# The last feed-forward of a two-layer hybrid block: order of two batches on four engines

**Trace summary.** The page is one execution under the profiler, slowest core; times in us unless marked ns, Lnnn a source line. Parts: engine busy times, 40 slices in busy tenths (PEclk is TensorE's granted clock), DMA queues, the critical chain, the costliest instruction groups (busy, mean ns, idle before and its releaser), DMA issues.

```text
span 155.6 us, 2762 instructions; the slowest of 8 cores (154.0 to 155.6 us)
## 1 busy us (share of the span) xinstructions
PE 138.6 (89%) x957; PEld 86.0 (55%) x957; DVE 106.9 (69%) x292; ACT 92.3 (59%) x221; POOL 55.4 (36%) x103
## 2 busy tenths in 40 slices
PE   6699979999999798899999986999998999889880
PEld 2264757677665464464555754676875646355320
DVE  5699876747757346668699689587997413865582
ACT  7353785769846834361575874379876784345330
POOL 7224255566627830501039952332260500130000
PEclk9999999999999999999999999699999999999998
DMA  5820000000000000000000000000000000000101
GB/s 58 252 93 0 0 4 0 2 2 6 0 0 0 4 0 0 0 4 0 0 0 2 0 0 0 4 0 0 6 0 0 4 0 0 0 0 0 40 0 34
DMA packets 1822, 2.01 MB, mean 13 GB/s; under 512 B 144, under 2 KB 1424, under 8 KB 1808
## 3 DMA queue, kind: packets, MB, share of 16 engines
q1 hardware_dynamic: 1808, 1.83, 4.6%
HBM read 1.57 MB, written 0.26 MB: 12 GB/s over the span
## 4 chain that ended last, share of the span: by engine, by line
PE 61%; DVE 20%; ACT 10%; issue 4%; POOL 2%; DVEq 0%; POOLq 0%
PE ps L419 8%; PE ps L228 7%; PE ps L368 7%; DVE rmax L576 5%; PE ps L400 5%; PE ps L381 5%; ACT probs L501 3%; PE ps L743 2%; PE ps L397 2%; PE ps L773 2%; PE ps L787 2%; PE ps L779 2%; PE ps L337 2%; POOL rstd L262 2%; ACT h L821 2%
## 5 line engine op out<-in xcount | busy, mean ns | idle before, releaser
L576 DVE TENSOR_REDUCE rmax<-ps 128x2 f32<-128x512 f32 (+1 forms) x56 | 36.4, 685 | 9.5 <-PE ps L372 4.5
L501 ACT ACTIVATE probs<-ps 128x384 f32<-128x384 f32 (+1 forms) x64 | 33.3, 542 | 16.1 <-PE ps L400 8.1
L228 PE MATMUL ps<-zeros_h 128*128 128x512 bf16 x101 | 29.9, 399 | 1.4 <-POOL zeros_h L159 1.4
L653 POOL TENSOR_TENSOR km<-qk,const_in 96x512 fp32r<-96x512 f32 (+1 forms) x14 | 17.5, 1250 | 34.9 <-DVE qk L557 22.8
L368 PE MATMUL ps<-km,qk 96*128 96x512 f32 x56 | 23.3, 461 | 2.2 <-POOL km L653 1.2
L419 PE MATMUL ps<-probs,vx 128*32 128x256 f32 (+1 forms) x256 | 19.0, 373 | 1.1 <-DVE probs L592 1.1
L262 POOL TENSOR_TENSOR rstd<-veps,minus_half 128x2 f32<-128x2 f32 x8 | 5.7, 713 | 35.5 <-DVE veps L257 35.3
L400 PE MATMUL ps<-qk,km 128*128 128x256 f32 x64 | 13.4, 306 | 0.7 <-ACT probs L501 0.7
L368 PEld LDWEIGHTS ps<-km,qk 96*128 96x128 f32 x56 | 10.3, 195 | 6.3 <-issue 5.0
L662 POOL TENSOR_SCALAR_AFFINE_SELECT probs<-probs 128x256 f32<-128x256 f32 x30 | 11.4, 405 | 6.5 <-ACT probs L501 6.4
L228 PEld LDWEIGHTS ps<-zeros_h 128*128 128x128 bf16 x101 | 8.5, 104 | 8.9 <-issue 4.0
(11 more groups left out here) (145 smaller groups left out, 259.3 us busy)
## 6 DMA issues: line engine op xcount, KB each, us to landing
wf_in<-weights_f SPq DMA_DIRECT2D x1, 436.0 KB, 5.9
wb_in<-weights_b SPq DMA_DIRECT2D x1, 389.0 KB, 6.4
X<-x_in SPq DMA_DIRECT2D x2, 128.0 KB, 3.6
wa_in<-weights_a SPq DMA_DIRECT2D x1, 256.0 KB, 4.4
y_out<-X SPq DMA_DIRECT2D x2, 128.0 KB, 2.0
causal_in<-causal SPq DMA_DIRECT2D x1, 128.0 KB, 4.7
const_in<-const SPq DMA_DIRECT2D x1, 66.5 KB, 3.3
```

The source lines that it names most:

```text
L228: nc.tensor.matmul(S["ps"][0:rows, bank, :], S["zeros_h"][:, 0:rows], S["zeros_h"][:], start=True, stop=True)
L501: act.activation(probs[:, u % 2, i, 0:cols], ST[i % 2][:, 0:cols], ACT.Exp, scale=scale).then_inc(S["ex"], 1)
L576: dve.reduce_max(rmax[:, u % 2, t, heads], MX[n % 3][:, 0:cols].rearrange("p (i k) -> p i k", k=keys), AX).then_inc(S["red"], 1)
L653: pool.tensor_tensor(km[0:SL, g, 0:n, :], qk[0:SL, g, 1, :].bitcast(F32).unsqueeze(1).broadcast_to([SL, n, T]), S["const"]["head_rows"][0: ...
```

**Timings so far.**

| what | value |
|---|---|
| time, median of 3 runs | 157.32 us (157.21 to 157.7) |
| profiled execution: its time, and the span of its slowest core | 157.28 us, 155.6 us |
| busy share of the span: PE, DVE, ACT, POOL | 89%, 69%, 59%, 36% |
| chain that ended last, by engine | PE 61%, DVE 20%, ACT 10%, issue 4% |
| window 126 to 153 us: granted TensorE clock | 1.00 in each of its stretches |
| window 148 to 153 us: PE, DVE, ACT busy | 3.33, 4.27, 1.47 us |

**Task.**

```python
x = x + attn_a(layernorm(x)); x = x + ffn(layernorm(x))      # pass 0
x = x + attn_b(layernorm(x)); x = x + ffn(layernorm(x))      # pass 1

def ffn(x):                                    # per batch row: [256, 128]
    gf = global_net(x.mean(over tokens))       # 128 -> 64 -> 32 -> 1, gelu, sigmoid
    out = x
    for _ in range(3):                         # NUM_CYCLES
        tf = coupling_net(out)                 # 128 -> 128 -> 64 -> 32 -> 1 per token, gelu, sigmoid
        combined = 0.7 * gf + 0.3 * tf
        coupling = 0.1 + adaptive_range * (combined - 0.5) * 2.0
        out = out + coupling * twist(out)      # twist: [o_r, o_i, p_r, p_i] -> [p_r, -p_i, -o_r, o_i]
    return out
```

**Patch.** In pass 1 TensorE, ScalarE and VectorE get a list of steps of their own, last_feed_forward, in place of feed_forward(1) and the steps behind it. In it the attention output of the second batch (transpose, normalise, projection, residual, layer norm) goes ahead of more of the first batch's work. The second batch's first cycle runs beside the first batch's second, its second cycle beside the first batch's third. The state of pass 1 is no longer combined after two cycles: GpSimd forms X + N ahead (add_state), and VectorE adds cycle by cycle (first_cycle, second_cycle). The filler matmuls of this stretch are 18 instead of 29. Pass 0 keeps its order.

```diff
--- before.py
+++ after.py
@@ -106,7 +106,7 @@
             ("gh1", [D // 2, NB], F32), ("gh2", [D // 4, NB], F32), ("gate", [P, NB], F32), ("off", [P, NB], F32),
             ("h1", [P, NB, T], F32), ("h2", [P, NB, HT], F32), ("h3", [64, NB, HT], F32),
             ("w0", [P, NB, 2, D], F32), ("w1_stream", [P, NB, 2, D], F32), ("u_stream", [P, NB, 2, 2, D], F32),
-            ("tht", [P, NB, CYCLES, 2], F32), ("ct", [P, NB, CYCLES, 2], F32), ("minus_c", [P, NB, 2], F32),
+            ("tht", [P, NB, CYCLES, 2], F32), ("ct", [P, NB, CYCLES, 2], F32), ("minus_c", [P, NB, 2], F32), ("minus_c1", [P, NB, 2], F32),
             ("alpha", [P, NB, 2], F32), ("beta", [P, NB, 2], F32), ("minus_beta", [P, NB, 2], F32),
             ("base", [P, NT, D], F32), ("tw", [P, NT, D], F32)):
         S[name] = sb(name, shape, dt)
@@ -707,6 +707,7 @@
         "turned", "h1m", "uw_mm", "u_turned", "h2m", "h3m", "tkm", "gate_mm"))
     copied, g1a, g2a, g3a, tta, gact = (by_batch(n) for n in ("copied", "g1a", "g2a", "g3a", "tta", "gate_act"))
     ur, updated, twisted, offr, dstep = (by_batch(n) for n in ("u_ready", "updated", "twisted", "off_ready", "dve_step"))
+    added, minus_c1 = by_batch("state_added"), S["minus_c1"]
     counts = S.setdefault("dve_step_counts", [0] * NB)
     rows = [slice(2 * b, 2 * b + 2) for b in range(NB)]
     coupled = {}
@@ -909,6 +910,33 @@
         dve.scalar_tensor_tensor(base[:, n, :], tN[:, n, :], be, base[:, n, :], ALU.mult, ALU.add)
         done(dve.scalar_tensor_tensor(tw[:, n, :], N[:, n, :], mb, tw[:, n, :], ALU.mult, ALU.add), b)
 
+    def first_cycle(b, t):
+
+        dve, n = nc.vector, 2 * b + t
+        c, mc = ct[:, b, 0, t:t + 1], minus_c[:, b, t:t + 1]
+        if t == 0:
+            after(dve, twisted, b, 1, 1)
+            dve.wait_ge(added[b], 1)
+        all_done(b)
+        dve.scalar_tensor_tensor(tw[:, n, :], N[:, n, :], mc, tN[:, n, :], ALU.mult, ALU.add)
+        dve.scalar_tensor_tensor(N[:, n, :], tN[:, n, :], c, N[:, n, :], ALU.mult, ALU.add)
+        done(dve.scalar_tensor_tensor(base[:, n, :], tN[:, n, :], c, base[:, n, :], ALU.mult, ALU.add), b)
+
+    def second_cycle(b):
+
+        dve = nc.vector
+        all_done(b)
+        done(dve.tensor_scalar(minus_c1[:, b, :], ct[:, b, 1, :], -1.0, None, ALU.mult), b)
+        for t in range(2):
+            n = 2 * b + t
+            last = dve.scalar_tensor_tensor(base[:, n, :], tw[:, n, :], ct[:, b, 1, t:t + 1], base[:, n, :], ALU.mult, ALU.add)
+        done(last, b)
+        all_done(b)
+        for t in range(2):
+            n = 2 * b + t
+            last = dve.scalar_tensor_tensor(tw[:, n, :], N[:, n, :], minus_c1[:, b, t:t + 1], tw[:, n, :], ALU.mult, ALU.add)
+        done(last, b)
+
     def update(b):
 
         dve = nc.vector
@@ -921,7 +949,7 @@
         last.then_inc(updated[b], 1)
 
     step.offset, step.copy_w, step.combine = offset, copy_w, combine
-    step.next_u, step.next_w = next_u, next_w
+    step.next_u, step.next_w, step.first_cycle, step.second_cycle = next_u, next_w, first_cycle, second_cycle
     step.token_coupling, step.two_cycles, step.update = token_coupling, two_cycles, update
 
 
@@ -934,6 +962,13 @@
         for to, from_, sign in ((0, 2, 1.0), (3, 1, 1.0), (1, 3, -1.0), (2, 0, -1.0)):
             last = pool.tensor_scalar(dst[:, :, to * q:(to + 1) * q], src[:, :, from_ * q:(from_ + 1) * q], sign, None, ALU.mult)
         last.then_inc(twisted[b], 1)
+
+    def add_state(b):
+        pool = nc.gpsimd
+        pool.wait_ge(S["normed"], NB * p + b + 1)
+        pool.tensor_tensor(base[:, rows[b], :], X[:, rows[b], :], N[:, rows[b], :], ALU.add).then_inc(added[b], 1)
+
+    step.add_state = add_state
 
     def each(per_token):
         return per_token.unsqueeze(2).broadcast_to([P, 2, D])
@@ -1180,6 +1215,56 @@
             ff.layer4(1, 0)
             busy(0, 5)
 
+        def last_feed_forward():
+
+            ff, B = ffs[1], NB + 1
+            att.times_v(B, G - 1)
+            ff.layer1(0)
+            ff.gate_layer(0, 0)
+            att.turn_o(B)
+            ff.layer2(0, 0)
+            ff.gate_layer(0, 1)
+            ff.layer1_tokens(0)
+            att.turn_y(B)
+            ff.layer3(0, 0)
+            ff.gate_layer(0, 2)
+            att.project(B)
+            ff.layer4(0, 0)
+            busy(0, 4)
+            ff.turn_u(0, 1)
+            busy(0, 1)
+            ff.turn(1)
+            ff.layer2(0, 1)
+            busy(0, 1)
+            ff.layer1(1)
+            ff.layer3(0, 1)
+            ff.gate_layer(1, 0)
+            ff.layer2(1, 0)
+            ff.layer4(0, 1)
+            ff.gate_layer(1, 1)
+            ff.layer1_tokens(1)
+            ff.layer3(1, 0)
+            ff.gate_layer(1, 2)
+            ff.layer4(1, 0)
+            ff.turn_u(0, 2)
+            busy(0, 1)
+            ff.layer2(0, 2)
+            ff.turn_u(1, 1)
+            ff.layer3(0, 2)
+            ff.layer2(1, 1)
+            ff.layer4(0, 2)
+            busy(0, 1)
+            ff.layer3(1, 1)
+            busy(0, 2)
+            ff.layer4(1, 1)
+            busy(0, 4)
+            ff.turn_u(1, 2)
+            busy(0, 2)
+            ff.layer2(1, 2)
+            busy(0, 2)
+            ff.layer3(1, 2)
+            ff.layer4(1, 2)
+
         pe.wait_ge(S["busy_ready"], 1)
         busy(6, 13)
         att.turn_x(0, att.MX[2])
@@ -1234,21 +1319,7 @@
         for u in range(2, UNITS - 2):
             unit(1, u)
         last_units(1)
-        feed_forward(1)
-        ffs[1].turn_u(1, 1)
-        busy(0, 2)
-        ffs[1].layer2(1, 1)
-        busy(0, 2)
-        ffs[1].layer3(1, 1)
-        busy(0, 2)
-        ffs[1].layer4(1, 1)
-        busy(0, 4)
-        ffs[1].turn_u(1, 2)
-        busy(0, 2)
-        ffs[1].layer2(1, 2)
-        busy(0, 2)
-        ffs[1].layer3(1, 2)
-        ffs[1].layer4(1, 2)
+        last_feed_forward()
 
     @block.scalar
     def _(act):
@@ -1340,6 +1411,42 @@
             ff.tanh_tokens(1, 0)
             ff.gelu1(1, 1)
 
+        def last_feed_forward():
+            ff = ffs[1]
+            ff.load_table(ACT.Gelu)
+            ff.gelu1(0, 0)
+            ff.gate_activation(0, 0)
+            ff.gelu2(0, 0)
+            ff.gate_activation(0, 1)
+            att.copy_yT_act(NB + 1)
+            ff.gelu3(0, 0)
+            ff.gate_activation(0, 2)
+            ff.tanh_tokens(0, 0)
+            ff.gelu1(0, 1)
+            ff.copy(1)
+            ff.gelu2(0, 1)
+            ff.gelu1(1, 0)
+            ff.gate_activation(1, 0)
+            ff.gelu3(0, 1)
+            ff.gelu2(1, 0)
+            ff.gate_activation(1, 1)
+            ff.tanh_tokens(0, 1)
+            ff.gelu3(1, 0)
+            ff.gate_activation(1, 2)
+            ff.tanh_tokens(1, 0)
+            ff.gelu1(0, 2)
+            ff.gelu2(0, 2)
+            ff.gelu1(1, 1)
+            ff.gelu3(0, 2)
+            ff.gelu2(1, 1)
+            ff.tanh_tokens(0, 2)
+            ff.gelu3(1, 1)
+            ff.tanh_tokens(1, 1)
+            ff.gelu1(1, 2)
+            ff.gelu2(1, 2)
+            ff.gelu3(1, 2)
+            ff.tanh_tokens(1, 2)
+
         pre.max_rows(act, (2, 3))
         pre.high_parts("a")
         att.copy_xh(0, att.MX[2])
@@ -1369,14 +1476,7 @@
         first_unit(NB)
         for u in range(1, UNITS):
             unit(1, u)
-        feed_forward(1)
-        ffs[1].gelu2(1, 1)
-        ffs[1].gelu3(1, 1)
-        ffs[1].tanh_tokens(1, 1)
-        ffs[1].gelu1(1, 2)
-        ffs[1].gelu2(1, 2)
-        ffs[1].gelu3(1, 2)
-        ffs[1].tanh_tokens(1, 2)
+        last_feed_forward()
 
     @block.vector
     def _(dve):
@@ -1457,10 +1557,43 @@
             ff.combine(0, 0)
             ff.combine(0, 1)
             ff.copy_w(1)
-            if p == 0:
-                ff.token_coupling(0, 2)
-                ff.update(0)
+            ff.token_coupling(0, 2)
+            ff.update(0)
             ff.offset(1)
+
+        def last_feed_forward():
+            ff, B = ffs[1], NB + 1
+            att.copy_o_dve(B)
+            att.normalise(B)
+            ff.copy_w(0)
+            att.add_residual(B)
+            dve.wait_ge(S["res"], B + 1)
+            ln.sums(after_norm(1, 1), 1)
+            ln.moments(after_norm(1, 1))
+            ff.offset(0)
+            ff.token_coupling(0, 0)
+            ff.next_u(0, 0)
+            ln.scaled(after_norm(1, 1), 1, S["N"][:, 2:4, :]).then_inc(S["normed"], 1)
+            ff.next_w(0)
+            ff.first_cycle(0, 0)
+            ff.first_cycle(0, 1)
+            ff.token_coupling(0, 1)
+            ff.next_u(0, 1)
+            ff.copy_w(1)
+            ff.offset(1)
+            ff.token_coupling(1, 0)
+            ff.next_u(1, 0)
+            ff.next_w(1)
+            ff.second_cycle(0)
+            ff.first_cycle(1, 0)
+            ff.token_coupling(1, 1)
+            ff.next_u(1, 1)
+            ff.token_coupling(0, 2)
+            ff.update(0)
+            ff.first_cycle(1, 1)
+            ff.second_cycle(1)
+            ff.token_coupling(1, 2)
```

(18 more changed lines are left out.)

**Outcome.** Change in run time: +1.3%.

The changed kernel took 160.42 us (median of 4 executions, 158.46 to 162.02), the kernel before in the same rounds 157.51 us (157.21 to 158.51). The ratio is 1.0129, with a 95% interval of 1.0081 to 1.0178: slower. The profiled execution took 158.46 us, the shortest of the four.

The account below looks back on a forecast made before the run. The prediction took one serial chain behind attention, the second batch's normalised rows and three cycles, as the bound, not any engine's throughput. 157.3 less 2.2 for an earlier first u plus 0.1 for interleaving gave 155.2 us, range 154.3 to 156.6.

Parts of the forecast that it names:

- its rows 1.1 us earlier: Second batch's normalised rows N in pass 1: start near 134.55 us instead of 135.63, 1.1 us won.
- its first u about 2.2 us earlier: Second batch's first cycle: 1.1 us from N, 0.5 from its transpose's copy, 0.6 from reordered activations and ct.
- Interleaving the first batch's last cycle: First batch's last cycle, run between second-batch work: costs back about 0.1 us of the gain.
- the rival named against the forecast: In-order queues make batches wait at every step, and fewer fillers lower TensorE's clock: 158.8 us; chance of slower 0.10.
- The cycle-by-cycle state: VectorE between last u and last ct: about 3.4 us of work in 3.4 us, just fits or costs 0.1.
- The sum, 157.3 - 2.2 + 0.1: Whole kernel: time before, less the second batch's earlier first u, plus the interleaving cost, giving 155.2 us.
- the other half of that rival: TensorE's granted clock falls with fewer filler matmuls, doubling each cycle's roughly 1.8 us of matmul in two cycles: +3.6 us.
- the 10% for slower: Chance of 0.10 given to the changed kernel being slower, against 0.85 for faster and 0.05 for within 0.3%.

**Why the prediction was wrong.**

The forecast was 155.2 us, faster; the kernel became 1.3% slower (median 160.42 us for 157.51). The main cause: the change leaves TensorE less to do between 132 and 143 us (18 filler matmuls for 29, with new gaps; busy for 8.79 of these 11 us on a core that kept its clock, 10.05 before), and on several of the eight cores, five in the trace, its granted clock falls from 1.00 to 0.50 for about 7 to 10 us. The slowest core sets the time. With eight fillers put back into gaps of the changed kernel (busy for 10.55 of the 11 us) all cores held 1.00 from 101 to 150 us and it took 155.82 us, 0.9868 of the kernel before. With 11 fillers taken from the old order alone (busy for 8.50 of the 11 us) five cores fell and it took 161.53 us, 1.0201 of before.

- **The second batch would get its rows 1.1 us earlier and its first u about 2.2 us earlier.** Right. On the slowest core the residual add came at 131.89 us (131.9 forecast, 133.36 before), N, the normalised rows, at 134.44 (134.55 forecast, 135.63 before), u, the input of the next layer 1, at 141.66 (143.88 before): 2.22 us.
- **Interleaving the first batch's last cycle would cost about 0.1 us.** Right, where the clock holds: a core that kept it (core 7) needed 8.95 us from that u to its last update, before 8.79 us were needed. So of the rival named against the forecast, one half, that each batch waits for the other at every step, cost 0.16 us.
- **The cycle-by-cycle state would just fit on VectorE ahead of the last ct (the coupling), or cost 0.1 us.** It fits and costs nothing: on core 7 VectorE was idle for 0.33 us ahead of that ct, waiting for ScalarE's tanh.
- **The sum, 157.3 - 2.2 + 0.1, took every duration at a granted clock of 1.00.** This step failed. The fall was named as the other half of that rival, but put into the 10% for slower instead of into the likeliest case. Its size was about right: two cycles at half clock were priced at +3.6 us, and core 1, at half for about 10 us, lost 12.17 - 8.95 = 3.22 us against core 7; cores at half for about 7 us lost 2.1 to 2.3. The two profiled executions add up with it: 157.28 - 2.22 + 0.16 + 3.22 = 158.44 us, and the changed kernel took 158.46. That was the shortest of its four executions. The other three have no trace; their slowest cores had a mean clock of 0.919 to 0.929, 0.950 here, so they lost more clock.

What could have been read ahead: an estimate from times of the kernel before shows the gap. With the residual add at 131.9 us, as forecast, the projection is done by then; layer 4 (0.35 us) and four fillers (1.04 us) follow it and end near 133.3, and the first batch's first u, forecast for the time up to 134.5, cannot be transposed until about 134.2. That is some 0.9 us of idle TensorE, and the trace has 1.06. The count of fillers was known too. And the forecast took the clock to be 1.00 until 153 us, while the page of the kernel before has a fall in it:

```profile
PEclk9999999999999999999999999699999999999998
```

On core 3, whose page this is, it stood at 0.50 from 97 to 99 us, behind a stretch from 93 to 96 us in which TensorE was busy for 1.48 of 3 us; seven of the eight cores had such a fall. The Trainium skill, TensorE: Matmul & The Clock Gate, in its part on the HAM clock gate, has a gate in front of the array follow how busy the engine has recently been, with two levels, 1.2 and 2.4 GHz. The traces here agree: finely read, the clock stands at 1.00 or 0.50, and each fall named here came behind a stretch in which TensorE had idle time. Not every such stretch brought one: core 6 of the old order without the 11 fillers was busy for 7.92 of the 11 us from 132 to 143 us and kept its clock.

Which stretch: two of them count. With fillers added at 133 us alone, all eight cores fell between 142 and 144 us and none from 101 us to there (157.3 us, ratio 0.9946). With fillers added around 140 to 142 us alone, seven cores did not fall ahead of 150 us in the trace, but one fell near 136 us, stayed at half for about 17 us and took 159.3 us. Only both together held all eight in the trace. The mean clocks of all executions bear this out: of the 15 without the added fillers at 133 us (the changed kernel, and the one with fillers at 140 to 142 us alone), seven had a core at a mean clock of 0.939 or lower; of the 15 with them none had one below 0.950. With fillers at 133 us alone each of ten executions had a core at 0.959 or lower, with both sets none of five had one below 0.978.

Why cores with one program differ: the changed kernel had three cores that kept the clock and five that did not, and in another execution of it, of 160.61 us, cores took from 153.1 us at a mean clock of 0.989 to 158.9 us at 0.929. The Trainium skill, TensorE: Matmul & The Clock Gate, in its part on the HAM clock gate, says that the gate looks in a rhythm that does not restart with the kernel. No run here shows that rhythm; they show only that the cores' falls differ from core to core and from execution to execution, and the cause of that stays open. Which share of the thinning comes from the missing fillers and which from the new places of the gaps was not separated.

**What to carry to other kernels.**

Filler matmuls on zeros are part of a schedule: when an order is changed, see where TensorE will now wait, and put fillers into those gaps before judging the order, else the clock decides the comparison. On eight cores the clock of the worst core is what is paid for, so look at the granted clock of every core before believing that an order is slower. A fall that the kernel before already has, as near 97 us here, is a warning to price one in the forecast. A busy share of 5.00 in 5 us can mean half the clock instead of more work.

**What the runs showed that was not expected.**

- The clock fell although TensorE was busy for most of the time ahead: core 0 of the kernel with fillers at 140 to 142 us alone fell near 136 us, after the engine had been busy for 2.64 of the 3.8 us from 132 us on.
- Once fallen it stayed low for long while the engine showed as fully busy: about 17 us on that core (5.00 of 5 us in each of three windows at 0.50 to 0.51), about 10 us on core 1 of the changed kernel.
- How long a fall lasted set its price: about 7 us at half clock cost 2.1 to 2.3 us, about 10 us cost 3.2, and the 17 us on that core 0 cost 6.4, against cores of the same order that kept the clock.
- With fillers at 133 us alone the eight cores fell nearly together, for about 7 us, and that kernel, with the clock lost on every core, was still no slower than the one before (0.9946). That later falls are always the shorter ones is not shown: in the old order without the 11 fillers, falls from 141 to 143 us on lasted about 10 us.
